# Silu in one ACT pass, and four DVE passes shifted to ACT and POOL, in an eight-core Mamba and FFN layer

## The chip, the cores and the metric

The kernel runs on all 8 cores of one Trainium2 chip. Each core computes one of the 8 sequences by itself; the cores exchange nothing. The metric is the device time of the slowest core, in microseconds. The engines are PE (matrix multiply), DVE (vector), ACT (scalar, activation functions), POOL (GpSimd) and SP, which issues DMAs here; ACT and POOL issue DMAs too, from their own queues, in the order of their instructions.

## The reference

For each sequence x of 4096 steps with 1024 features (cut to what is computed; `silu(v) = v * sigmoid(v)`):

```python
h = layernorm(x) * (1 + ca) + sa
xn = layernorm(h) * gamma + beta
u, res = split(xn @ W_in + b_in)               # 2048 channels each
u = silu(causal_conv4(u) + conv_b)
dt, Bm, Cm = split(u @ W_x)                    # 64, 16, 16
delta = softplus(dt @ W_dt + b_dt)
# for each of 2048 channels and 16 states n:
#   s_t = exp(delta_t * A[n]) * s_(t-1) + delta_t * u_t * B_t[n]
#   y_t = sum_n s_t[n] * C_t[n] + u_t * D
y = y * silu(res)
x = x + ga * (y @ W_out + b_out + h)
q = quant(layernorm(x) * (1 + cb) + sb)        # round(16 v), clipped, / 16
m = relu(quant(q @ quant(w1).T + b1))
out = x + gb * (quant(m) @ quant(w2).T + b2)
```

## The kernel before

Features lie on the partitions (128 at a time), time along the columns. Time is cut into 8 sections of 512 steps (`SEC`), two of which make a scan section of 1024 (`SS`). A small planner, `Ctx`, records every instruction in the queue of its engine and works out the semaphore waits from buffers: an instruction waits for the last writer of what it reads, and for the last writer and all readers of what it writes. A buffer is tracked as a whole, whichever part of it is touched. Each queue is executed strictly in the recorded order. Rotating sets of buffers (`Rot`) hand out their members in turn: `r_small` and `r_f32` have three each, `r_dA`, `r_bt`, `r_h` and `r_wsl` two.

**Start.** Constants, the modulation vector (384 small matmuls) and the preparation of W_in (`prep_weight`), up to about 990 us.

**`phase_a1(s)`, a projection section.** Two halves of 256 columns go through two layer normalizations (`layernorm_stats`: squares on POOL, column sums on PE, Ln and Exp on ACT, two broadcast DMAs). Then 8 waves of 32 matmuls follow (L717), which fill the four banks `PS_W`; each bank is evicted by ACT before PE may start the next wave. Waves 0 to 3 are the u half, 16 tiles: L734 evicts with the bias, DVE puts three halo columns in front (L738), does the convolution in four steps (L743, 749, 755, 761), saves the halo (L766); then L770 (Tanh of half the value) and L773 on DVE, (tanh + 1) * z, which is twice the silu. Waves 4 to 7 are the residual half, 16 tiles: L780 (Tanh) and L785 (Identity), both from PSUM, L790 on DVE multiplies them, and POOL's queue stores the tile into `sres_hbm`. Each takes three members of `r_small`. After each tile `pump(1)` lets pending work emit its next piece. At the end the section's `b_su` is stored in four DMAs from POOL's queue, and 16 matmuls (L809) give dt, B and C. The factor 2 of each doubled silu is taken back further on: 0.5 in `c_Dd`, in L821 to L829, in L893 and in L981.

**`phase_a2(ssec)`, a scan section.** 8 groups of two channel tiles. At a group's start, for each tile: 4 matmuls in all, L881 on DVE, L886 (Exp) and L889 (Ln) on ACT into `b_dl`, two halves per tile, and L893 on DVE: `b_du` = 0.5 * u * delta. Then 16 states times two tiles: L949 on ACT (`dA`, an Exp), L954 on POOL (`bt`), the scan L959 on DVE, the product with C one step later (L913 on DVE for even n, L917 on POOL for odd n), two matmuls that add it up (L922), and `pump(1)`. B and C are broadcast by DMAs from ACT's queue, once for two states.

**`phase_a3_ffn(s)`, a generator.** Output projection (L1026) with its evictions (L1042, 1049, 1055 into `b_x1`), then in two halves the copy `x1bf` (L1066), layer norm and quantization into `b_xq`, then the first FFN layer in 8 waves of 4 tiles: 32 matmuls (L1115), and all four evictions in one piece: L1132 on ACT, L1137 on DVE (rounding and upper limit), L1140 on DVE (lower limit 0, into `b_h2q`). The second layer has 2 waves of 128 matmuls (L1157).

**The order.** Projections of sections 0 to 3 with the preparation of the other weights pumped in (two pieces per tile); scan 0; then three times: two projections (none are left the third time), and a scan with two FFN calls pumped in; the last two FFN calls run alone. An FFN call has some 74 pieces, a scan section 256 pump points, so the two calls fill the first 60% of it.

The loop around the edited lines of the FFN:

```python
for mi in range(4):
    act(... tb <- bank, Identity ...)          # L1132
    dve(... tb2 <- tb ...)                     # L1137
    dve(... b_h2q <- max(tb2, 0) ...)          # L1140
yield
```

## Time and profile before

| | us |
|---|---|
| median of 2 runs | 12,861.68 (12,855.45 to 12,867.9) |
| the profiled execution | 12,846.73 |
| span of its slowest core (core 0) | 12,845.2 |
| spans of the other cores | 12,777.8 to 12,843.9 |
| DVE busy | 6690.9 (52%) |
| POOL busy | 4625.5 (36%) |
| PE busy | 3348.7 (26%) |
| ACT busy | 2457.4 (19%) |

By stage: the start until 990; projections 0 to 3 until 2963; scan 0 until 4917; projections 4 and 5 until 5480; scan 1 until 7490, with FFN work up to about 6700; projections 6 and 7 until 8075; scans 2 and 3 until 12,155, each with FFN work in its first part; the last two FFN calls until 12,845.

The profile lists, for groups of instructions or for single ones, the time of one, and the idle time of the engine just before it with what ended that wait. Busy shares are means over stages with different limits, so a stage's timeline has to be read beside them.

### The profile page before, as it was taken

To read this page: it belongs to the slowest core of one execution; us is meant where nothing else is said; L and a number is where in the kernel's file an instruction comes from. 1 tells how busy PE (TensorE), PEld (TensorE's weight loads), DVE (VectorE), ACT (ScalarE), POOL (GpSimd) and SP (SyncE) were. 2 spreads that over 40 slices of the span, in tenths; PEclk is the share of its full clock that TensorE was granted. 3 is DMA by queue.
4 is the path that set the end of the run, shared out by engine and by line. 5 is a ranking of instruction groups with operands and counts; after the bars stand their busy time and mean duration, and the time that the engine had idled before them with its cause. 6 is when DMAs were issued, how large, how long until landed. Compare 5 with 4: busy or idle time off the path is not lost.

```text
span 12845.2 us, 69083 instructions; the slowest of 8 cores (12777.8 to 12845.2 us)
## 1 busy us (share of the span) xinstructions
PE 3348.7 (26%) x10752; PEld 1122.7 (9%) x10752; DVE 6690.9 (52%) x6816; ACT 2457.4 (19%) x3324; POOL 4625.5 (36%) x2292
## 2 busy tenths in 40 slices
PE   0001211111111113334241123243421234331255
PEld 0000000000000001111010001011100011110022
DVE  1102123224577774366677753566677766667622
ACT  0011211111122222212122222121222121222111
POOL 0000000002466661145456621444466544456500
PEclk9997565555555555667675556576655566665577
DMA  1122212212111111222221112222211223221132
GB/s 50 54 58 52 65 57 53 63 53 62 55 49 48 46 48 52 64 73 90 73 88 46 51 47 61 78 86 77 80 58 49 76 62 98 60 80 48 52 91 86
DMA packets 416777, 815.20 MB, mean 63 GB/s; under 512 B 50896, under 2 KB 240080, under 8 KB 414288
## 3 DMA queue, kind: packets, MB, share of 16 engines
q1 hardware_dynamic: 304336, 460.24, 12.1%
q10 hardware_dynamic: 87552, 274.77, 7.6%
q0 software_dynamic: 24448, 75.78, 1.6%
q14 instruction: 343, 2.81, 0.1%
q8 instruction: 98, 1.61, 0.1%
HBM read 699.17 MB, written 105.12 MB: 63 GB/s over the span
## 4 chain that ended last, share of the span: by engine, by line
DVE 29%; DMA 20%; issue 17%; PE 14%; POOL 11%; ACT 6%; SPq 1%; DVEq 1%; ACTq 0%; POOLq 0%
DVE r_h L959 14%; POOL r_bt L954 9%; DVE r_tmp L913 5%; PE ps L717 4%; PE ps L1115 3%; DMA r_wst<-wmod 3%; PE ps L1026 3%; DMA r_Brep<-bc_hbm 2%; DMA r_wst<-W_in 2%; PE ps L1157 2%; DMA r_rep<-r_statb 2%; DMA r_wsl<-yg_hbm 2%; POOL r_xbf L590 2%; DMA r_wst<-w2T 2%; DMA r_wst<-w1T 1%
## 5 line engine op out<-in xcount | busy, mean ns | idle before, releaser
L959 DVE TENSOR_TENSOR_SCAN r_h<-r_dA,st_h,r_bt 128x1024 f32<-128x1024 bf16 x1024 | 3567.1, 3483 | 1168.6 <-POOL r_bt L954 1094.4
L954 POOL TENSOR_TENSOR r_bt<-b_du,r_Brep 128x1024 bf16<-128x1024 bf16 x1024 | 2878.0, 2819 | 1772.7 <-DVE r_h L959 866.5
L922 PE MATMUL ps<-r_tmp,c_eye 128*128 128x512 bf16 x2048 | 950.1, 564 | 5616.2 <-DVE r_tmp L913 3767.9
L949 ACT ACTIVATE r_dA<-b_dl,c_A 128x1024 bf16<-128x1024 bf16 x1024 | 1164.7, 1145 | 3424.0 <-DVE r_h L959 3358.8
L917 POOL TENSOR_TENSOR r_tmp<-r_h,r_Crep 128x1024 bf16<-128x1024 f32 x512 | 1326.6, 2591 | 1158.5 <-DVE st_h L963 1128.3
L913 DVE TENSOR_TENSOR r_tmp<-r_h,r_Crep 128x1024 bf16<-128x1024 f32 x512 | 1044.0, 2039 | 27.6 <-issue 4.7
L717 PE MATMUL ps<-b_xn,r_wsl 128*128 128x512 bf16 x2048 | 614.4, 464 | 1616.3 <-DMA r_wsl<-win_bf 1155.3
L137 POOL DMA_DIRECT2D sres_hbm<-r_small x128 | 69.6, 544 | 2339.9 <-DVE r_small L790 1395.4
L922 PEld LDWEIGHTS ps<-r_tmp,c_eye 128*128 128x128 bf16 x2048 | 154.9, 103 | 6325.7 <-issue 6280.7
L590 POOL TENSOR_TENSOR r_xbf<-r_xbf 128x256 bf16<-128x256 bf16 x256 | 154.3, 637 | 1515.9 <-DVE r_xbf L658 1132.4
L1115 PE MATMUL ps<-b_xq,r_wsl 128*128 128x512 bf16 x2048 | 583.8, 443 | 108.8 <-ACT r_f L1132 59.3
L1157 PE MATMUL ps<-b_h2q,r_wsl 128*128 128x512 bf16 x2048 | 533.0, 420 | 29.5 <-ACT r_f L1174 10.2
L1026 PE MATMUL ps<-r_wsl 128*128 128x512 bf16 x1024 | 357.4, 525 | 277.3 <-DMA r_wsl<-yg_hbm 276.4
L790 DVE SCALAR_TENSOR_TENSOR r_small<-r_small 128x512 bf16<-128x512 bf16 x128 | 88.6, 692 | 629.7 <-ACT r_small L785 481.4
L717 PEld LDWEIGHTS ps<-b_xn,r_wsl 128*128 128x128 bf16 x2048 | 231.0, 114 | 1999.6 <-issue 1859.3
L563 DVE TENSOR_SCALAR r_wst<-r_wst 128x256 f32<-128x256 f32 x256 | 100.2, 391 | 580.4 <-ACT r_wst L559 580.4
L1132 ACT ACTIVATE r_f<-ps,c_b1m 128x512 f32<-128x512 f32 x256 | 168.9, 685 | 819.2 <-PE ps L1115 681.8
L487 DVE CAST r_wsl<-r_wst 128x128 bf16<-128x128 f32 x384 | 87.1, 227 | 402.8 <-DMA r_wst<-wmod 382.8
L559 ACT ACTIVATE r_wst<-r_wst,c_cst 128x256 f32<-128x256 f32 x256 | 129.2, 505 | 846.2 <-DMA r_wst<-w2T 470.2
L599 PE MATMUL ps<-r_xbf,c_ones 128*1 128x256 bf16 x256 | 59.7, 413 | 807.4 <-DVE r_xbf L658 707.0
L1115 PEld LDWEIGHTS ps<-b_xq,r_wsl 128*128 128x128 bf16 x2048 | 228.3, 112 | 470.8 <-issue 321.6
L137 POOL DMA_DIRECT2D outT<-r_f x64 | 36.6, 571 | 641.7 <-DVE r_f L1179 632.0
(114 smaller groups left out, 3943.6 us busy)
## 6 DMA issues: line engine op xcount, KB each, us to landing
r_Brep<-bc_hbm ACTq DMA_DIRECT2D x256, 512.0 KB, 3.9
r_Crep<-bc_hbm ACTq DMA_DIRECT2D x256, 512.0 KB, 5.0
r_wsl<-win_bf SPq DMA_DIRECT2D x128, 512.0 KB, 4.0
r_wsl<-w1q_bf SPq DMA_DIRECT2D x128, 512.0 KB, 3.7
r_wsl<-w2q_bf SPq DMA_DIRECT2D x128, 512.0 KB, 3.7
r_wsl<-wout_bf SPq DMA_DIRECT2D x64, 512.0 KB, 3.7
r_wsl<-yg_hbm SPq DMA_DIRECT2D x64, 512.0 KB, 4.5
r_wst<-wmod SPq DMA_DIRECT2D x384, 64.0 KB, 1.9
```

Of the source, the lines that this page charges most:

```text
L590: pool(lambda e, k=k: e.tensor_tensor(sq_buf.ap[:, k * width:(k + 1) * width], src_bf.ap[:, col0(k):col0(k) + width], src_bf.ap[:, col0(k) ...
L717: tok = pe(lambda e, k=k, ko=ko, mi=mi, bank=bank, wb=wb: e.matmul(bank.ap[:, 0:SEC], wb.ap[:, ko + mi * 128:ko + (mi + 1) * 128], b_xn.ap ...
L913: dve(lambda e, hb=hb, tmp=tmp, Crep=Crep, no=no: e.tensor_tensor(tmp.ap[:], hb.ap[:], Crep.ap[:, no:no + SS], OP.mult), reads=(hb, Crep), ...
L917: pool(lambda e, hb=hb, tmp=tmp, Crep=Crep, no=no: e.tensor_tensor(tmp.ap[:], hb.ap[:], Crep.ap[:, no:no + SS], OP.mult), reads=(hb, Crep) ...
L922: pe(lambda e, bank=bank, tmp=tmp, hh=hh, pn=pn: e.matmul(bank.ap[:, 0:512], c_eye.ap[:], tmp.ap[:, hh * 512:(hh + 1) * 512], start=(pn == ...
L949: act(lambda e, gi=gi, idx=idx, dA=dA: e.activation(dA.ap[:], b_dl.ap[:, gi * SS:(gi + 1) * SS], AF.Exp, scale=c_A.ap[:, idx:idx + 1]), re ...
L954: pool(lambda e, gi=gi, bt=bt, Brep=Brep, no=no: e.tensor_tensor(bt.ap[:], b_du.ap[:, gi * SS:(gi + 1) * SS], Brep.ap[:, no:no + SS], OP.m ...
L959: dve(lambda e, dA=dA, bt=bt, hb=hb, idx=idx: e.tensor_tensor_scan(hb.ap[:], dA.ap[:], bt.ap[:], st_h.ap[:, idx:idx + 1], op0=OP.mult, op1 ...
L1026: yg=ygc: e.matmul(bank.ap[:, 0:SEC], w.ap[:, ko + mi * 128:ko + (mi + 1) * 128], yg.ap[:, ko:ko + SEC], start=(k == 0), stop=(k == G - 1)),
L1115: hc=hc: e.matmul(bank.ap[:, 0:HC], wb.ap[:, ko + mi * 128:ko + (mi + 1) * 128], b_xq.ap[:, k * SEC + hc * HC:k * SEC + (hc + 1) * HC], st ...
L1132: act(lambda e, m=m, hc=hc, bank=bank, tb=tb: e.activation(tb.ap[:, 0:HC], bank.ap[:, 0:HC], AF.Identity, scale=1.0 / 64.0, bias=c_b1m.ap[ ...
L1157: w2s=w2cur: e.matmul(bank.ap[:, 0:HC], w2s.ap[:, ko + mi * 128:ko + (mi + 1) * 128], b_h2q.ap[:, k * HC:(k + 1) * HC], start=(k == 0), st ...
```

## The change

- `phase_a1`, u half: L770 and L773 become one ACT pass with Silu, straight into `b_su`.
- `phase_a1`, residual half: L780, L785 and L790 become one ACT pass with Silu and bias; the tile takes one member of `r_small` instead of three.
- The factors 0.5 that made up for the doubled values become 1.0 or go.
- `b_du` is now a product on POOL instead of one on DVE.
- The copy `x1bf` goes from DVE to POOL.
- The lower limit 0 of the first FFN layer's result goes from DVE (`max`) to ACT (Relu).

```diff
-            c_Dd.ap[:, g * 128:(g + 1) * 128], w.ap[:, 0:128], 0.5, None, op0=OP.mult),
+            c_Dd.ap[:, g * 128:(g + 1) * 128], w.ap[:, 0:128], 1.0, None, op0=OP.mult),
...
-                    tzb = r_f32.get()
-                    act(lambda e, zb=zb, tzb=tzb: e.activation(
-                        tzb.ap[:, 0:SEC], zb.ap[:, 0:SEC], AF.Tanh, scale=0.5),
-                        reads=(zb,), writes=(tzb,))
-                    dve(lambda e, g=g, zb=zb, tzb=tzb: e.scalar_tensor_tensor(
-                        b_su.ap[:, g * SEC:(g + 1) * SEC], tzb.ap[:, 0:SEC], 1.0,
-                        zb.ap[:, 0:SEC], op0=OP.add, op1=OP.mult),
-                        reads=(tzb, zb), writes=(b_su,))
+                    act(lambda e, g=g, zb=zb: e.activation(
+                        b_su.ap[:, g * SEC:(g + 1) * SEC], zb.ap[:, 0:SEC],
+                        AF.Silu), reads=(zb,), writes=(b_su,))
                 else:
                     rti = m - G
-                    tr = r_small.get()
-                    act(... tr <- bank, AF.Tanh, scale=0.5, bias=c_bir_h ...)
-                    rsb = r_small.get()
-                    act(... rsb <- bank, AF.Identity, bias=c_bir ...)
-                    srt = r_small.get()
-                    dve(... srt <- (tr + 1) * rsb ...)
+                    srt = r_small.get()
+                    act(lambda e, rti=rti, bank=bank, srt=srt: e.activation(
+                        srt.ap[:, 0:SEC], bank.ap[:, 0:SEC], AF.Silu,
+                        bias=c_bir.ap[:, rti:rti + 1]),
+                        reads=(bank, c_bir), writes=(srt,))
                     dma_gp(sres_hbm[...], srt.ap[:, 0:SEC], reads=(srt,), ...)
...
-                dve(lambda e, gi=gi, sug=sug: e.scalar_tensor_tensor(
-                    b_du.ap[:, gi * SS:(gi + 1) * SS], sug.ap[:], 0.5,
-                    b_dl.ap[:, gi * SS:(gi + 1) * SS], op0=OP.mult, op1=OP.mult),
+                pool(lambda e, gi=gi, sug=sug: e.tensor_tensor(
+                    b_du.ap[:, gi * SS:(gi + 1) * SS], sug.ap[:],
+                    b_dl.ap[:, gi * SS:(gi + 1) * SS], OP.mult),
                     reads=(sug, b_dl), writes=(b_du,))
...
-            dve(lambda e, hq=hq, x1bf=x1bf: e.tensor_copy(
+            pool(lambda e, hq=hq, x1bf=x1bf: e.tensor_copy(
...
-                    dve(lambda e, m=m, hc=hc, tb2=tb2: e.tensor_scalar(
+                    act(lambda e, m=m, hc=hc, tb2=tb2: e.activation(
                         b_h2q.ap[:, m * HC:(m + 1) * HC], tb2.ap[:, 0:HC],
-                        0.0, None, op0=OP.max), reads=(tb2,), writes=(b_h2q,))
+                        AF.Relu), reads=(tb2,), writes=(b_h2q,))
```

## Rows read from the trace of the kernel before

**Rows 1.** Busy us by stage: PE, PEld, DVE, ACT, POOL; clock, DMA share, GB/s.

```profile
4917.00:5480.00 563.00, 203.53 (x666) 75.25 (x666) 211.52 (x407) 135.68 (x216) 74.92 (x100) 0.62 0.22 60
5480.00:6700.00 1220.00, 454.05 (x1506) 163.17 (x1507) 782.55 (x687) 255.85 (x312) 552.20 (x259) 0.66 0.26 79
...
12349.00:12410.00 61.00, 45.35 (x193) 18.30 (x192) 19.40 (x48) 15.84 (x24) 0.00 (x0) 1.00 0.36 104
```

**Rows 2.** Groups by line: busy us, mean ns of one, idle before and its releasers.

```profile
L959 DVE TENSOR_TENSOR_SCAN r_h<-r_dA,st_h,r_bt 128x1024 f32<-128x1024 bf16 x1024 | 3567.1, 3483 | 1168.6 <-POOL r_bt L954 1094.4 <-ACT r_dA L949 22.2 <-DVE r_tmp L913 0.9
L954 POOL TENSOR_TENSOR r_bt<-b_du,r_Brep 128x1024 bf16<-128x1024 bf16 x1024 | 2878.0, 2819 | 1772.7 <-DVE r_h L959 866.5 <-DMA r_Brep<-bc_hbm 857.5 <-DVE r_f L1049 23.8
...
L1132 ACT ACTIVATE r_f<-ps,c_b1m 128x512 f32<-128x512 f32 x256 | 168.9, 685 | 819.2 <-PE ps L1115 681.8 <-DVE b_h2q L1140 137.5
...
L770 ACT ACT_TABLE_LOAD x8 | 10.3, 1283 | 27.7 <-DVE st_halo L766 27.7
```

**Rows 3.** Timeline, a residual wave: start us, us, engine, line, [idle before <-releaser].

```profile
5091.34 0.69 ACT L780 ACTIVATE r_small<-ps,c_bir_h 128x512 bf16<-128x512 f32 x1 [9.51 <-PE ps L717]
...
5096.56 0.69 DVE L790 SCALAR_TENSOR_TENSOR r_small<-r_small 128x512 bf16<-128x512 bf16 x1 [3.02 <-DMA sres_hbm<-r_small]
...
5102.38 0.59 PE L717 MATMUL ps<-b_xn,r_wsl 128*128 128x512 bf16 x1 [3.04 <-ACT r_small L785]
```

**Rows 4.** Critical chain, residual waves of section 4: start us, us, what.

```profile
5062.56 8.64 PE ps L717 x29
...
5124.08 8.60 PE ps L717 x29
```

**Rows 5.** Timeline, a tile of the u half, no preparation.

```profile
5003.38 0.63 ACT L770 ACTIVATE r_f<-r_small 128x512 f32<-128x512 bf16 x1 [3.45 <-DVE st_halo L766]
5003.92 0.67 ACT L734 ACTIVATE r_uraw<-ps,c_biu 128x512 bf16<-128x512 f32 x1
...
5004.80 0.16 DVE L738 COPY r_uraw<-st_halo 128x3 bf16<-128x3 bf16 x1
```

**Rows 6.** Timeline, a tile of the u half, with preparation pumped in.

```profile
1663.63 0.49 ACT L559 ACTIVATE r_wst<-r_wst,c_cst 128x256 f32<-128x256 f32 x1
...
1664.51 0.28 DVE L563 TENSOR_SCALAR r_wst<-r_wst 128x256 f32<-128x256 f32 x1
```

**Rows 7.** Timeline, a first-layer block in the tail.

```profile
12369.57 1.26 ACT L1132 ACTIVATE r_f<-ps,c_b1m 128x512 f32<-128x512 f32 x2 [6.77 <-PE ps L1115]
12370.36 0.43 DVE L1137 TENSOR_SCALAR r_f<-r_f 128x512 f32<-128x512 f32 x1 [6.50 <-ACT r_f L1132]
...
12373.12 6.42 PE L1115 MATMUL ps<-b_xq,r_wsl 128*128 128x512 bf16 x29 [0.49 <-ACT r_f L1132]
```

**Rows 8.** Timeline, a first-layer block in scan section 1, DVE free.

```profile
5803.20 1.27 ACT L1132 ACTIVATE r_f<-ps,c_b1m 128x512 f32<-128x512 f32 x2 [12.69 <-PE ps L1115]
...
5806.51 1.14 ACT L949 ACTIVATE r_dA<-b_dl,c_A 128x1024 bf16<-128x1024 bf16 x1
...
5807.81 2.35 DVE L959 TENSOR_TENSOR_SCAN r_h<-r_dA,st_h,r_bt 128x1024 f32<-128x1024 bf16 x1
```

**Rows 9.** Timeline, a block in scan section 1, POOL at work.

```profile
5844.14 1.26 ACT L1132 ACTIVATE r_f<-ps,c_b1m 128x512 f32<-128x512 f32 x2 [10.71 <-PE ps L1115]
...
5851.26 2.35 DVE L959 TENSOR_TENSOR_SCAN r_h<-r_dA,st_h,r_bt 128x1024 f32<-128x1024 bf16 x1
```

**Rows 10.** Timeline, the start of a group in scan section 0.

```profile
3820.54 1.22 DVE L893 SCALAR_TENSOR_TENSOR b_du<-r_sug,b_dl 128x1024 bf16<-128x1024 bf16 x1 [2.13 <-ACT b_dl L889]
...
3823.24 0.63 ACT L889 ACTIVATE b_dl<-r_f 128x512 bf16<-128x512 f32 x1
...
3828.92 4.18 POOL L954 TENSOR_TENSOR r_bt<-b_du,r_Brep 128x1024 bf16<-128x1024 bf16 x2 [9.54 <-DMA r_Brep<-bc_hbm]
```

**Rows 11.** Timeline, the copy `x1bf` and the squares in the tail.

```profile
12275.21 0.69 DVE L1066 COPY r_xbf<-b_x 128x2048 bf16<-128x2048 bf16 x1
12276.06 4.83 POOL L590 TENSOR_TENSOR r_xbf<-r_xbf 128x256 bf16<-128x256 bf16 x8 [116.14 <-DVE r_xbf L1066]
```

More of the change, by code:

```diff
@@ L821, in phase_a1 @@
         act(lambda e: e.activation(dtb.ap[0:64, half * SEC:(half + 1) * SEC],
-                                   bank.ap[0:64, 0:SEC], AF.Identity, scale=0.5),
+                                   bank.ap[0:64, 0:SEC], AF.Identity),
             reads=(bank,), writes=(dtb,) if half == 1 else (),
@@ L825, in phase_a1 @@
         act(lambda e: e.activation(Bsb.ap[0:16, half * SEC:(half + 1) * SEC],
-                                   bank.ap[64:80, 0:SEC], AF.Identity, scale=0.5),
+                                   bank.ap[64:80, 0:SEC], AF.Identity),
             reads=(bank,), writes=(Bsb,) if half == 1 else (),
@@ L829, in phase_a1 @@
         act(lambda e: e.activation(Csb.ap[0:16, half * SEC:(half + 1) * SEC],
-                                   bank.ap[96:112, 0:SEC], AF.Identity, scale=0.5),
+                                   bank.ap[96:112, 0:SEC], AF.Identity),
             reads=(bank,), writes=(Csb,) if half == 1 else (),
@@ L982, in phase_a2 @@
                         yv.ap[:, hh * 512:(hh + 1) * 512], bank.ap[:, 0:512],
-                        AF.Identity, scale=0.5),
+                        AF.Identity),
                         reads=(bank,), writes=(yv,) if hh == 1 else (),
```

10 lines of the change are left out of this document (removed).

## The prediction

> **What bounds the kernel now.** I first read the busy time by stage [rows 1]. No engine is full anywhere. In the selective scan the vector engine (DVE) is the busiest: 783 of 1220 us where the feed-forward block (FFN) is pumped in between. In the projection stages without weight preparation (4917 to 5480) DVE is busy 212 of 563 us and PE 204: those are chains of waits. So a busy total moved from DVE to ACT proves nothing; each edit has to be priced in the chain in which it stands. The groups by line [rows 2] give the counts: 1024 scans, 256 first-layer evictions (64 blocks of four tiles, two FFN calls of eight blocks in the tail and six in the scans, so 16 and 48), and 8 table loads before Tanh. After that I read single tiles in the timeline, each for the queue order and what ended each wait.
>
> **Silu in place of Tanh, residual half, stages without preparation.** In a wave PE fills four banks and waits until ACT has read all four. Now tile 0 is evicted from 5091.34 on, PE starts again at 5102.38 [rows 3]: 11.0 us. The pace is not ACT's: with three `r_small` buffers taken per tile, the product always lands in the same buffer, and L790 waits for the store of the tile before ("DMA sres_hbm"), 3.7 us per tile. With one buffer per tile the first three tiles wait for nothing; the fourth waits for the store of the first: 0.69 (Silu, as L780) + 3.0 (from the end of L790 at 5093.54 to the next one at 5096.56) + 0.69 + 0.1 = 4.5 us. The critical chain has PE restarting at 5062.56 and, three waves later, at 5124.08 [rows 4]: 61.5 us, 20.5 a wave. Each gives 11.0 - 4.5 = 6.5 us, three in a call and four such calls: 78 us. The fourth wave's stores end earlier by 3 x 3.0 us less what is above, some 8.5 us, and the next section's squares stand behind them in POOL's queue: 17 us for two calls; before a scan that is given back, since b_du now stands behind the stores too. **-95 us.** If the store went on pacing every tile (0.69 + 3.0 = 3.7 us each, as now), nothing would come: bound 0.
>
> **The same, u half.** Removing L773 (0.69 us) looks like 128 x 0.69. But the next tile's first DVE work (L738, 5004.80) needs L734, which stands behind the activation in ACT's queue and ends at 5004.59 [rows 5]. So 0.1 us per tile is left; taken as nothing (at most 0.69 x 48 = 33). Where weight preparation runs in between, the load, L559, L563, L566, store and next load are one chain, and L563 starts behind L773 at 1664.51 though L559 ended at 1664.12 [rows 6]: 0.29 us a tile after a wait of 0.1, 48 tiles in three calls, 14 us. In a residual wave there, one ACT pass (0.58) and L790's delay of L563 (0.29) leave this chain once: 0.87 us x 12, and 0.58 x 4 in the call whose pieces need no DVE: 13 us. **-27 us.**
>
> **Relu on ACT.** This is the costly edit. ACT's queue is strict in its order: L1132(0), relu(0), L1132(1), and so on, and relu(i) needs L1137(i) from DVE. The four evictions, which now run ahead of DVE, become one chain. Per tile: 0.69 + 0.10 + 0.43 (L1137) + 0.09 + 0.54 (start to start of two ACT passes, 5003.38 to 5003.92 in [rows 5]) = 1.85 us. Relu itself is no row of before; its bounds are 0.63 (ACT from SBUF, L770) and 0.69 (from PSUM); I take 0.63. In the tail PE restarts when the fourth is evicted: 12369.57 to 12373.12 now [rows 7], 3.40 to the end of the pass; afterwards 3 x 1.85 + 0.69 = 6.24. +2.84 x 16 = **+45 us**.
>
> In the scans the block holds more. Behind it in ACT's queue stand the next `dA` (L949) and the issue of the B and C loads, and the next scan waits for them: scan at 5807.81, 4.61 us after the first eviction [rows 8]; ACT is what releases it. Afterwards relu(3) starts at 3 x 1.85 + 0.69 + 0.10 + 0.43 + 0.09 = 6.86, dA at 7.40, and the scan at 8.71: +4.1 us. Of the 48 blocks 33 are of this kind or wait for the B load behind it (36 less three at a group's end): 33 x 4.1 = 137, and 3 x 2 = 6. In the other 12 POOL is at work as the block begins and slows L1137 and L1140 (scan at 5851.26, 7.1 us after 5844.14 [rows 9]); one of the two slowed passes leaves, and I work out +2.75: 33. **+176 us.** The lower bound is a relu hidden after all (below); the upper 4.3 in all 48, 206.
>
> **b_du on POOL.** At the start of each group of 2 x 16 scans: L893 on DVE holds back L881 of the second tile, and this edit seems to free it. But `b_dl` is tracked as one buffer: the second L889 has to wait until the first product has read it, now on POOL. Now L893 starts at 3820.54 and the next L889 at 3823.24 [rows 10]. On POOL the product takes 2.1 us (half of the pair L954 at 3828.92), the next L889 can start at 3822.75: 0.49 us earlier, 29 times. **-14 us**; the second product is done before the B load lands. Contention bounds it above: L954's mean is 2.82 and the scan's 3.48 against 2.35 alone [rows 2, 8], so POOL and DVE slow each other. At twice 2.1 the term is +1.6 x 29 = +46. Behind a late b_du in POOL's queue stand the first `bt` of the group, and the scan behind them. The Trainium skill (GPSIMD Engine Reference, Specifications) has POOL share its SBUF interfaces with DVE, contended by DVE work in a two-port mode or with two SBUF inputs. By that rule L881, which reads PSUM, would not slow the product, and the sum keeps -14; without it it is +46, which makes 13,002.
>
> **x1bf on POOL.** L1066 takes 0.69 on DVE, then eight squares on POOL 4.83 [rows 11]. A POOL copy of 2048 columns has no row: it lies between 0.69 and 4.83 (the same columns, squared in eight pieces). I take 2.1, the time of one L954, which reads as many elements (2 x 1024) [rows 10]. In the tail it is on the path: +1.4 x 4 = **+6 us**. In the scans POOL can start it while DVE still scans (2.35 alone, [rows 8]), where L1066 had to wait its turn: 2.35 + 0.69 - 2.1 = 0.9 us less, 12 times, **-11 us** (bounds 12 x (4.83 - 3.04) = +21 and 12 x -2.35 = -28). The scale factors that go from 0.5 to 1.0 cost nothing: the same instructions with other constants.
>
> **Sum.** -95 - 27 + 45 + 176 - 14 + 6 - 11 = +80 us. The profiled execution took 12,846.7 us (span 12,845.2), so 12,927; the median of the runs is 15 above it: 12,942, rounded to **12,940 us**, +0.6%.
>
> PE's clock could add either sign: the waves of the tail have a granted clock of 1.00, those of the residual half a mean of 0.62, a mix of 1.2 and 2.4 GHz [rows 1], and 29 matmuls take 6.42 us in the one [rows 7] and 8.6 in the other [rows 4]. The pauses between them become alike (6.2 and 4.5 us, from 3.4 and 11.0). If the clock falls in the tail, that is +2.2 x 14 = +31; if it stays up in the others, 2.2 x 16 = -35. I leave them as cancelling.
>
> **Rivals.**
> - *Relu is off the path* (12,639). ACT is busy in only 256 of 1220 us there [rows 1], so the pass hides, and the scans' blocks get 4 x 0.43 us shorter: 12,942 - 176 - 45 - 48 x 1.7 = 12,639, -1.7%. For it speaks the share; against it the queue order, and dA, which starts 1.3 us ahead of the scan and takes 1.14 [rows 8]. 8 in 100.
> - *The stores keep the pace of the residual half* (13,037): 0 of 95. For it speaks that the store's wait is what ends last now; against it that three buffers allow one tile per 3.7 / 3 = 1.2 us. 10 in 100, part of the gain lost included.
> - *POOL's new work collides with DVE* (13,002): the product at 4.2 us. For it the long means above, against it that DVE's work of that moment is L881 alone. 12 in 100.
> - *Table swaps, the slower side.* If Relu and Identity are not held together with Exp, Ln and Silu, ACT loads a table each time (1.28 us, [rows 2]): two per scan block, 48 x 2 x 1.28 = 123, and two per u tile, 128 x 2 x 1.28 = 329: 12,942 + 452 = 13,394, +4%. It passes 2% from (257 - 80) / 1.28 = 138 loads on. Against it: Identity alternates with Tanh at 8 loads in 256 passes. Silu and Relu are seen nowhere. 6 in 100. The Trainium skill (ScalarE: Activation LUTs, Table sets) says that relu and identity are in every set; by that the loads stay at 17 to 18 and the time at 12,942. No run here shows it yet.
> - *The forecast*: 12,855 to 13,030 by its bounds; 60 in 100. Something unseen, either side: 4.
>
> **Numbers.** 12,845 to 13,040 leaves out the hidden relu, the swaps and a little of the rest: 8 in 10 inside. A change under about 2% (257 us) is what I call the same: 0.85. Over 2% slower: the swaps, and large contention, 0.10. Over 2% faster: the better half of the hidden relu, 0.05.
>
> **What the profile will show.** PE restarts 14 us apart in residual waves, and L790's wait for the store is gone; ACT's table loads stay near 18; tail blocks need 6.2 us for four evictions; DVE waits about 4 us more for dA after each block; L773's removal leaves the u tiles' pace at 4.7 us. The prediction is wrong if dA is ready in time, if scans' mean length moves from 3.48 us, or if a load stands before each relu.

## The result, and the profile after

| | before | after |
|---|---|---|
| median, us | 12,855.21 (12,840.63 to 12,867.9, 6 runs) | 13,025.24 (12,997.34 to 13,031.44, 7 runs) |
| ratio to before | | 1.0128, 95% interval 1.0116 to 1.014 |
| the profiled execution, us | 12,846.73 | 13,002.13 |
| span of core 0 / core 6 | 12,845.2 / 12,843.9 | 12,998.9 / 13,000.6 |
| busy us: DVE, ACT | 6690.9, 2457.4 | 6359.2, 2524.0 |
| busy us: POOL, PE | 4625.5, 3348.7 | 4805.9, 3396.3 |

The change made the kernel 170 us slower (+1.3%). The forecast was 12,940 us, +80 on the time before. DVE lost 332 us of work and the end came later all the same. By stage, on cores 0 and 6 of the two profiled executions, and on the mean of all eight cores (all profile lines below are of core 0, the slowest core before):

| stage | forecast | measured, core 0 / core 6 | mean of the 8 cores |
|---|---|---|---|
| start | 0 | -14.5 / -29.9 | -11.2 |
| projections 0 to 3 | -27 | -8.8 / -12.5 | -11.0 |
| scan 0 | -3 | +8.4 / +2.6 | +3.9 |
| projections 4 to 7 | -95 | -76.9 / -69.1 | -75.6 |
| scans 1 to 3 | +155 | +165.7 / +195.6 | +185.1 |
| tail | +51 | +79.8 / +70.0 | +76.7 |

No edit gives the start other work (one scale factor there has another value); on cores 0 and 6 of the kernels below it lies between 977 and 1028 us, so that stage of a single core says nothing below some 30 us. Where small differences matter, the text below goes by the mean of the eight cores. (The start ends where the first projection section begins, a scan section runs from its first scan to its last, and what lies between is projections or tail.)

Busy time, clock and DMA by stretch of the kernel after, in the columns of [rows 1]: projections 4 and 5, the first part of scan 1, and five first-layer blocks of the tail.

```profile
4854.00:5403.00 549.00, 196.91 (x676) 74.76 (x676) 159.41 (x369) 120.28 (x196) 72.54 (x113) 0.63 0.25 66
5403.20:6640.00 1236.80, 450.52 (x1456) 160.11 (x1456) 724.21 (x596) 283.18 (x367) 566.61 (x259) 0.65 0.25 75
12420.49:12498.00 77.51, 49.43 (x160) 17.94 (x160) 8.55 (x20) 24.68 (x41) 0.00 (x0) 0.78 0.23 68
```

The second row and its counterpart in [rows 1] do not start at the same point of scan 1. Taken from its first scan to its last, scan 1 has 1354 us of DVE work where it had 1400, and lasts 2077 us where it lasted 2019. In the tail PE's granted clock has gone from 1.00 to 0.78. The groups by line of the kernel after, in the columns of [rows 2]:

```profile
L945 DVE TENSOR_TENSOR_SCAN r_h<-r_dA,st_h,r_bt 128x1024 f32<-128x1024 bf16 x1024 | 3565.9, 3482 | 1406.4 <-POOL r_bt L940 1266.1 <-ACT r_dA L935 92.1 <-DVE r_tmp L899 1.4
...
L1118 ACT ACTIVATE r_f<-ps,c_b1m 128x512 f32<-128x512 f32 x256 | 172.5, 674 | 685.7 <-PE ps L1101 672.5 <-PE ps L908 13.1
...
L1126 ACT ACTIVATE b_h2q<-r_f 128x512 bf16<-128x512 f32 x256 | 161.1, 629 | 256.0 <-DVE r_f L1123 256.0
...
L879 POOL TENSOR_TENSOR b_du<-r_sug,b_dl 128x1024 bf16<-128x1024 bf16 x64 | 135.4, 2116 | 101.6 <-ACT b_dl L875 97.7 <-ACT r_f L872 3.8
...
L769 ACT ACT_TABLE_LOAD x8 | 10.3, 1283 | 29.0 <-DVE st_halo L766 29.0
```

Relu (L1126) costs ACT 161 us of passes and 256 us of waiting for DVE's L1123, 1.0 us a pass. The scan is as long as it was (3482 ns against 3483), but its wait for dA has grown from 22.2 to 92.1 us. Its wait for bt has grown too, from 1094 to 1266 us, but that is not Relu's: it is 1080 in the kernel with Relu alone (e2 below) and 1260 without Relu (e1), and it comes with b_du on POOL (1235 in f2, against 1075 in f1), where the scans got no longer by it. Table loads are 8, 6, 3 and 1, as before. The Trainium skill (ScalarE: Activation LUTs, Table sets) says that relu and identity are in every set; by that the count was to stay, and it did, with no load before any Relu. It names no set for Silu; here Silu comes with 8 loads where Tanh had 8.

The same page of the Trainium skill (Rules for kernel authors) sends relu and max to VectorE for its rate on bf16. The rows, whose input is f32, agree in direction: 629 ns a pass on ACT, and 508 ns on the mean for the same pass on DVE (in e1_relu_dve below). That is 256 x 0.12 = 31 us of passes, and the loss was some 270 us: nearly all of it is in the waiting, which the next lines show. A first-layer block of the tail in the timeline of the kernel after (the one before: [rows 7]):

```profile
12451.18 0.69 ACT L1118 ACTIVATE r_f<-ps,c_b1m 128x512 f32<-128x512 f32 x1 [6.90 <-PE ps L1101]
...
12452.04 0.43 DVE L1123 TENSOR_SCALAR r_f<-r_f 128x512 f32<-128x512 f32 x1 [8.54 <-ACT r_f L1118]
12452.61 0.63 ACT L1126 ACTIVATE b_h2q<-r_f 128x512 bf16<-128x512 f32 x1 [0.75 <-DVE r_f L1123]
12453.15 0.67 ACT L1118 ACTIVATE r_f<-ps,c_b1m 128x512 f32<-128x512 f32 x1
...
12457.87 9.14 PE L1101 MATMUL ps<-b_xq,r_wsl 128*128 128x512 bf16 x29 [1.58 <-ACT r_f L1118]
```

Eviction, DVE's pass and Relu are one chain of 1.97 us a tile, four evictions take 6.55 us (3.40 before), and then the same 29 matmuls take 9.14 us that took 6.42 in [rows 7]. The prediction had priced that second loss, and struck it out against a gain elsewhere. A block in scan 1 with DVE free (before: [rows 8]):

```profile
5754.87 0.69 ACT L1118 ACTIVATE r_f<-ps,c_b1m 128x512 f32<-128x512 f32 x1 [12.90 <-PE ps L1101]
...
5762.05 0.63 ACT L1126 ACTIVATE b_h2q<-r_f 128x512 bf16<-128x512 f32 x1 [0.75 <-DVE r_f L1123]
...
5762.58 1.13 ACT L935 ACTIVATE r_dA<-b_dl,c_A 128x1024 bf16<-128x1024 bf16 x1
...
5763.88 2.35 DVE L945 TENSOR_TENSOR_SCAN r_h<-r_dA,st_h,r_bt 128x1024 f32<-128x1024 bf16 x1 [1.99 <-ACT r_dA L935]
```

The scan starts 9.01 us after the first eviction, where it was 4.61; the forecast was 8.71. Only 1.99 us of this are the wait for dA that the prediction wanted to see; the rest is DVE's idle time inside the block, before each L1123. Over the 192 passes of L1137 (after: L1123) in the scans that idle time went from 83 to 293 us, and the wait for dA grew by 70; less the 97 us of L1140's passes that left DVE this is 183 us, about what the stage lost. Over all 48 blocks in the scans the way from the first eviction to the next scan went from 8.98 to 12.89 us on the mean (core 6: 8.80 to 12.86).

A residual wave of section 4 (before: [rows 3]):

```profile
5071.13 1.84 ACT L775 ACTIVATE r_small<-ps,c_bir 128x512 bf16<-128x512 f32 x3 [8.91 <-PE ps L717]
...
5075.37 0.69 ACT L775 ACTIVATE r_small<-ps,c_bir 128x512 bf16<-128x512 f32 x1 [2.40 <-DMA sres_hbm<-r_small]
5075.88 0.54 POOL L137 DMA_DIRECT2D sres_hbm<-r_small  x1 [2.92 <-DMA sres_hbm<-r_small]
5076.20 8.11 PE L717 MATMUL ps<-b_xn,r_wsl 128*128 128x512 bf16 x29 [2.71 <-ACT r_small L775]
```

Three tiles go at once and the fourth waits for a store, as forecast: PE's full run starts 5.07 us after the first eviction (11.04 before). The first two gaps between waves are 13.9 and 13.4 us, but the third is 17.5 (13.8, 13.7 and 16.6 on the mean of four calls and eight cores; before 20.1, 20.0 and 21.2).

### The profile page after: what moved, and what is told of

Read it like the earlier page. It is cut to its first block, busy times and chain, and to the rows that moved or that the text cites. A ratio compares the mean times of both kernels' runs of the same rounds, so it can differ in the third digit from the quotient of the medians.

```text
span 13000.6 us, 67758 instructions; the slowest of 8 cores (12938.1 to 13000.6 us)
## 1 busy us (share of the span) xinstructions
PE 3396.3 (26%) x10752; PEld 1135.5 (9%) x10752; DVE 6359.2 (49%) x6224; ACT 2524.0 (19%) x3452; POOL 4805.9 (37%) x2372
## 4 chain that ended last, share of the span: by engine, by line
DVE 28%; DMA 20%; issue 16%; PE 13%; POOL 12%; ACT 8%; SPq 1%; DVEq 1%; ACTq 0%; POOLq 0%
DVE r_h L945 14%; POOL r_bt L940 9%; DVE r_tmp L899 5%; PE ps L717 4%; DMA r_wst<-wmod 3%; PE ps L1101 3%; PE ps L1012 2%; DMA r_Brep<-bc_hbm 2%; PE ps L1143 2%; DMA r_wst<-W_in 2%; DMA r_rep<-r_statb 2%; DMA r_wsl<-yg_hbm 2%; DMA r_wst<-w2T 2%; POOL r_xbf L590 2%; DMA r_wst<-w1T 2%
## 5 line engine op out<-in xcount | busy, mean ns | idle before, releaser
L945 DVE TENSOR_TENSOR_SCAN r_h<-r_dA,st_h,r_bt 128x1024 f32<-128x1024 bf16 x1024 | 3565.9, 3482 | 1396.8 <-POOL r_bt L940 1256.4
L1101 PE MATMUL ps<-b_xq,r_wsl 128*128 128x512 bf16 x2048 | 644.7, 478 | 195.6 <-ACT r_f L1118 145.8
L1123 DVE TENSOR_SCALAR r_f<-r_f 128x512 f32<-128x512 f32 x256 | 130.1, 508 | 513.8 <-ACT r_f L1118 513.7
```

Source lines behind the costliest of these rows:

```text
L945: dve(lambda e, dA=dA, bt=bt, hb=hb, idx=idx: e.tensor_tensor_scan(hb.ap[:], dA.ap[:], bt.ap[:], st_h.ap[:, idx:idx + 1], op0=OP.mult, op1 ...
L1101: hc=hc: e.matmul(bank.ap[:, 0:HC], wb.ap[:, ko + mi * 128:ko + (mi + 1) * 128], b_xq.ap[:, k * SEC + hc * HC:k * SEC + (hc + 1) * HC], st ...
```

## The experiments

All times are medians; each ratio is to the kernel before, run beside it on the same chip.

### Relu undone, and Relu alone

e1_relu_dve is the changed kernel with this undone, and e2_relu_act_only the kernel before with this made:

```diff
-                    dve(lambda e, m=m, hc=hc, tb2=tb2: e.tensor_scalar(
+                    act(lambda e, m=m, hc=hc, tb2=tb2: e.activation(
                         b_h2q.ap[:, m * HC:(m + 1) * HC], tb2.ap[:, 0:HC],
-                        0.0, None, op0=OP.max), reads=(tb2,), writes=(b_h2q,))
+                        AF.Relu), reads=(tb2,), writes=(b_h2q,))
```

> The changed kernel with one edit undone: the max with 0 of the FFN's first layer is again a DVE pass, all else stays. Theory (Relu stands in ACT's queue between the evictions and costs what the stages show: about +190 us in the scans and +75 in the tail): 13,025 - 265 = 12,760 us, ratio 0.993 to the kernel before; four evictions of a tail block back at 3.4 us, their matmuls' granted clock back at 1.00, first eviction to next scan back at 9.0 us on the mean. Rival (the scans got longer through POOL's new work, b_du and x1bf): the scans keep their +60 us each, only the tail falls by 70, 12,950 us, ratio 1.007.

> The kernel before with one edit made: the max with 0 of the FFN's first layer as Relu on ACT. Theory (the prices add): 12,855 + 265 = 13,120 us, ratio 1.021; the three mixed scans +63 us each, the tail +75. Rival (Relu costs that much only together with Silu or with POOL's new work): less than +120 us, ratio under 1.010.

Measured: e1 12,757.76 us, ratio 0.9918 (0.9899 to 0.9937); e2 13,139.52 us, ratio 1.0217 (1.0197 to 1.0237). The prices add. In e2 the tail is 71.9 / 67.9 us longer (core 0 / core 6) and scans 1 to 3 together 164 / 217, with no other edit in the kernel; in e1 the wait of the scan for dA is back at 20.5 us, tail evictions take 3.40 us and the mean way to the next scan is 8.77. So Relu on ACT costs some 270 us by itself, and the rest of the change was worth about -112. On the mean of eight cores scans 1 to 3 last 6067 us in e1, 6069 in the kernel before and 6254 in the changed one, so the rival that POOL's work was behind the longer scans falls.

### The same passes on ACT, one tile later

e4_relu_one_behind keeps all 256 Relus on ACT and changes their place in the queue:

```diff
-                    tb2 = r_f32.get()
-                    dve(... tb2 <- tb ...)
-                    act(... b_h2q <- Relu(tb2) ...)
+                    dve(... tb <- tb ...)
+                    if late is not None:
+                        late()
+                    late = lambda m=m, tb=tb: act(... b_h2q <- Relu(tb) ...)
+                late()
```

> The changed kernel with Relu still on ACT, 256 passes as before, but issued one tile late: eviction 0, eviction 1, Relu 0, eviction 2, Relu 1, eviction 3, Relu 2, Relu 3; the DVE pass writes its own tile, so that one f32 buffer a tile is enough. ACT does the same work and waits less. Theory (the cost is the wait of ACT's queue for DVE, not ACT's passes): the next dA starts at 4.5 us after the first eviction in place of 7.4, +1.2 us for each of 48 blocks against the kernel before, some +45 in the scans; in the tail the four evictions take about 3.6 us, PE's clock stays up and the tail is within 10 us of the kernel before. 13,025 - 145 - 65 = 12,815 us, ratio 0.997. Rival (the passes themselves cost, or Relu disturbs DVE through the port or PE's pauses): 12,950 or more, ratio 1.007 or more.

Measured: 12,806.69 us, ratio 0.9958 (0.9944 to 0.9973). The start of one block in scan 1 and the dA behind it, and the tail's clock over seven blocks, in the columns of [rows 1]:

```profile
5757.65 1.27 ACT L1119 ACTIVATE r_f<-ps,c_b1m 128x512 f32<-128x512 f32 x2 [12.47 <-PE ps L1101]
5758.96 0.63 ACT L1128 ACTIVATE b_h2q<-r_f 128x512 bf16<-128x512 f32 x1
...
5762.48 1.13 ACT L935 ACTIVATE r_dA<-b_dl,c_A 128x1024 bf16<-128x1024 bf16 x1
```

```profile
12290.15:12365.34 75.19, 55.08 (x220) 22.07 (x224) 11.96 (x28) 33.03 (x56) 0.00 (x0) 0.95 0.34 98
```

dA starts 4.83 us after the first eviction in place of 7.71, with the same number of passes on ACT. In the tail four evictions take 3.66 us, the clock is at 0.95, and the stage is +1.3 / -4.7 us to before. Of the 267 us between the changed kernel and e1, issuing Relu late is therefore worth some 219 (13,025 to 12,807) and the passes 49 (12,807 to 12,758); with each kernel taken to the kernel before on its own chip it is 233 and 49. So the passes were the small part and the wait the large one. The edit also has a tile take one f32 buffer in place of two; no run separates that from the order.

### A pause without a Relu

g1_pause is the kernel before with evictions repeated in the tail:

```diff
+                    for _ in range({NSEC - 2: (1, 1, 1, 0), NSEC - 1: (2, 2, 1, 1)}
+                                   .get(s, (0, 0, 0, 0))[mi]):
+                        act(... the same eviction again ...)
```

> The kernel before, with no edit of the change, but with evictions repeated in the tail's first layer: three more of the same passes a block in the first call (one for each of tiles 0, 1 and 2), six more in the second. Nothing is computed otherwise. It makes PE's pause longer without a Relu and without anything behind Relu. A pass more takes 0.54 us, so four evictions should take about 5.0 us in the first call and 6.6 in the second, against 3.4. Theory (the part of the tail's loss that the chain doesn't explain, some 2 us a block, is PE's clock, which falls when the pause is long): blocks 15.3 us apart in the second call, not 13.4, with the matmuls' granted clock well under 1.00; in the first call 11.8 if the clock holds, up to 13.8 if it falls there too. Rival (the rest is Relu's own: its port, or the load of slabs that comes late when b_h2q is written late): 11.8 and 13.4 us, clock 1.00. Tail +26 + 26 us or so by the rival, +26 + 42 by the theory.

Measured: 12,915.02 us, ratio 1.0044 (1.003 to 1.0058); the tail is 67.0 / 59.7 us longer. The busy table of six blocks in each of the two calls, in the columns of [rows 1], and the full run of one block of the first call in the timeline:

```profile
12329.94:12411.87 81.93, 59.79 (x188) 21.41 (x192) 19.94 (x48) 26.89 (x43) 0.00 (x0) 0.75 0.26 77
12691.83:12789.90 98.07, 61.93 (x188) 21.77 (x192) 20.49 (x48) 39.38 (x60) 0.00 (x0) 0.72 0.22 65
```

```profile
12361.58 9.12 PE L1115 MATMUL ps<-b_xq,r_wsl 128*128 128x512 bf16 x30 [0.77 <-ACT r_f L1138]
```

In the first call four evictions took 4.76 us and the blocks came 13.65 us apart; with the old clock it would be 10.17 + (4.76 - 3.40) = 11.53. In the second they took 7.1 us with the last repeated pass, and the blocks came 16.3 apart on the mean, where 10.17 + 3.7 = 13.9. So 2.1 and 2.4 us a block are PE running slower, without a Relu anywhere, and in the changed kernel it is 15.4 - (10.17 + 3.15) = 2.1. The theory holds, and the clock had fallen at the shorter pause already, which I had left open. (The pauses missed their aim a little: 4.76 and 7.1 us for the expected 5.0 and 6.6, and the blocks of the second call came 16.3 us apart for the expected 15.3.)

The kernel before was not free of this either. Its first tail call, seven gaps between blocks, and the last of them alone, with four evictions in 3.40 us as in the others:

```profile
12349.22:12423.17 73.95, 55.77 (x224) 22.06 (x224) 22.64 (x56) 18.48 (x28) 0.00 (x0) 0.95 0.35 100
12410.26:12423.17 12.91, 10.49 (x32) 3.76 (x32) 3.23 (x8) 2.64 (x4) 0.00 (x0) 0.74 0.27 80
```

That block lasted 12.91 us where the others lasted 10.17. The row in [rows 1] is a stretch without such a block. Over the eight cores of the kernel before, 8 of 16 tail calls have a gap below a clock of 0.97, and in e4 15 of 16.

### The Silu edit, whole and by halves

e3_silu_only and f1_silu_again are one kernel: the Silu edit with its scale factors, and Relu, b_du and x1bf on DVE. Without the factor 0.5, b_du is there a plain product in place of a scaled one:

```diff
-                pool(lambda e, gi=gi, sug=sug: e.tensor_tensor(
+                dve(lambda e, gi=gi, sug=sug: e.tensor_tensor(
                     b_du.ap[:, gi * SS:(gi + 1) * SS], sug.ap[:],
                     b_dl.ap[:, gi * SS:(gi + 1) * SS], OP.mult),
```

> The kernel before with the Silu edit alone, both halves, with the scale factors that belong to it; Relu, b_du and x1bf stay on DVE. Theory (the gain of the projection stages is Silu's, -9 us in calls 0 to 3, -36 in calls 4 and 5, -41 in calls 6 and 7, and the scans are left as they were): 12,855 - 86 = 12,770 us, ratio 0.993. My forecast's terms gave -122, 12,733. Rival (the earlier stages' gain is given back at the first scan or was the POOL edits'): 12,820 or more, ratio 0.997 or more.

> The Silu edit alone once more (the same kernel as e3_silu_only), as the one to which the three kernels beside it are compared: 12,731 us, ratio 0.990 if the first figure holds; 0.993 or more if part of it was chance.

Measured: 12,731.12 us, ratio 0.9896 (0.9873 to 0.9919), and 12,723.82 us, ratio 0.9893 (0.9879 to 0.9907). Projections 4 to 7 gave 88.8, 90.8 (core 0) and 77.8, 79.5 us (core 6); projections 0 to 3 gave 22.5 and 26.3 (core 0), 39.2 and 25.0 us (core 6). Both kernels came out at the terms of the prediction (12,733) and not at the theory of e3 (12,770), which had taken only 9 us for projections 0 to 3, from the changed kernel. Two kernels with one half each (the residual half keeps the scaled b_du; the u half has the plain one, which belongs to it):

> The kernel before with Silu in the residual half alone; the u half has Tanh and its DVE product, b_du is the scaled product of 1.23 us. Theory (the gain of the Silu edit is the pause of the residual waves): waves 14, 14 and 17 us apart, calls 4 to 7 -85 us, 12,765 us, ratio 0.993; the rest of f1_silu_again's 130 us, some 45, is the u half and the shorter b_du (28 group starts x 0.7 = 20, four scan starts). Rival (the u half carries half of it, as its ACT pass and DVE product are 128 too): ratio 0.996 or more.

> The kernel before with Silu in the u half alone, and with b_du as the plain product on DVE (0.69 us), which belongs to it. Theory: the u waves without preparation stay 24 us apart, since L734 keeps its place in ACT's queue, and 3 x 16 tiles with preparation give 0.3 us each; with 28 x 0.7 at the group starts: -34 us, ratio 0.997. Rival (L773 and L769's DVE product are on the path of a tile): 128 x 0.5 more, -98 us, ratio 0.992.

Measured: g2 12,736.1 us, ratio 0.9907 (0.9894 to 0.9921); g3 12,803.33 us, ratio 0.9958 (0.9945 to 0.9972). Both came out faster than their theories (12,765 and -34 us); g2's rival falls, and g3 lies between its theory and its rival. The residual half has all of the gain of projections 4 to 7 (87.6 / 84.4 us; the u half 7.3 there on core 0 and nothing on core 6). The u half with b_du gives 53 us by the medians, of which the group starts give some 13: the 15 that stand free of FFN work take 24.6 us on the mean and not 25.05, and there are 28. The halves add up to 173 us and the whole gives 130. In the projections they do add (on the mean of eight cores 13 + 12 us in projections 0 to 3 and 84 + 1 in 4 to 7, for 23 and 84 in f1); the difference lies in the scans and in the start, where the mean of a kernel's eight cores moves by 10 to 20 us from kernel to kernel. No run here settles it further.

The b_du line in f1_silu_again, in the columns of [rows 2], against L893, which took DVE 1.22 us in [rows 10]:

```profile
L879 DVE TENSOR_TENSOR b_du<-r_sug,b_dl 128x1024 bf16<-128x1024 bf16 x64 | 44.3, 692 | 146.4 <-ACT b_dl L875 142.7 <-DMA r_sug<-su_hbm 3.6
```

0.69 us in place of 1.23 (and 2.12 on POOL), for the same elements in the same type: here the scaled product took DVE 1.8 times the plain one.

### b_du and x1bf on POOL, each by itself

f2_silu_bdu_pool and f3_silu_x1bf_pool are f1_silu_again with one pass moved back to POOL each:

```diff
# f2
-                dve(lambda e, gi=gi, sug=sug: e.tensor_tensor(
+                pool(lambda e, gi=gi, sug=sug: e.tensor_tensor(
# f3
-            dve(lambda e, hq=hq, x1bf=x1bf: e.tensor_copy(
+            pool(lambda e, hq=hq, x1bf=x1bf: e.tensor_copy(
```

> The Silu edit and b_du on POOL; x1bf and Relu stay on DVE. In e3_silu_only b_du is a plain product on DVE, 0.69 us against 1.23 before. Theory (b_du on POOL stands behind the section's stores in POOL's queue, so the way from the last projection wave to the scan takes 34 to 36 us in place of 30 to 31, four times, and at the starts of the groups POOL and the short DVE product come out alike): +17 us to f1_silu_again, ratio 0.991. Rival (my forecast: the product on POOL gives 0.5 us at each of 28 starts, and nothing before a scan): -14 us. Third (POOL's new work slows the scans): scans' stages +40 or more.

> The Silu edit and x1bf's copy on POOL; b_du and Relu stay on DVE. Theory (the copy takes 1.9 to 3.9 us on POOL against 0.69): tail +6, scans between -11 and +21; together within 20 us of f1_silu_again, ratio 0.990 to 0.991. Rival (POOL's queue is the bound of the scan, as the scan waits for bt 1,094 us, and twelve copies hold back the bt behind them): +40 us, ratio 0.993.

Measured: f2 12,751.46 us, ratio 0.9914 (0.9901 to 0.9927), 28 us above f1; f3 12,726.99 us, ratio 0.9896 (0.9879 to 0.9912), 3 us above it. POOL's timeline before scan 1, first in f1_silu_again, then in f2_silu_bdu_pool:

```profile
5377.78 0.75 POOL L137 DMA_DIRECT2D su_hbm<-b_su  x1 [3.11 <-DMA su_hbm<-b_su]
...
5379.56 4.19 POOL L940 TENSOR_TENSOR r_bt<-b_du,r_Brep 128x1024 bf16<-128x1024 bf16 x2
```

```profile
5369.78 0.75 POOL L137 DMA_DIRECT2D su_hbm<-b_su  x1 [3.23 <-DMA su_hbm<-b_su]
...
5371.55 2.13 POOL L879 TENSOR_TENSOR b_du<-r_sug,b_dl 128x1024 bf16<-128x1024 bf16 x1
5375.84 2.12 POOL L879 TENSOR_TENSOR b_du<-r_sug,b_dl 128x1024 bf16<-128x1024 bf16 x1 [2.17 <-ACT b_dl L875]
5380.21 4.19 POOL L940 TENSOR_TENSOR r_bt<-b_du,r_Brep 128x1024 bf16<-128x1024 bf16 x2 [2.25 <-DMA r_Brep<-bc_hbm]
```

On DVE the product is made while POOL still issues its stores, and bt follows them 1.8 us behind; on POOL it stands behind the stores, and bt comes 10.4 us behind them. From the last residual wave to the scan it is 30.7 and 30.2 us (scans 1 and 2) in f1, 34.8 and 36.1 in f2. At the free group starts both have 24.3 to 24.4 us on the mean. So the edit's gain there is the plain product's, wherever it runs, and what POOL adds is a loss of 4 to 6 us at scan 1 and 2 (4.4 at scan 0), 14 us in all. The 28 us of the medians are uncertain by some 20: on the mean of eight cores f2 is 8 us longer in the start, which has the same work, 10 and 9 in the projections and 8 us shorter in scans 1 to 3. So the traces show about half of the 28. The theory (+17, from the way to the scan) fits, and both rivals fall. x1bf costs nothing that can be measured.

The four prices, each to the kernel before or to f1: Silu with the plain b_du -130, b_du on POOL +28, x1bf on POOL +3, Relu on ACT +270, together +171. The change measured +170. That the two agree to 1 us is luck, since each small price is uncertain by some 20 us. By the mean of eight cores and without the start, the four are -110, +14, -6 and +279 (Relu from e2; +265 from e1 to the changed kernel), together 164 to 178, and the change is +179.

### What paces the residual waves

f4_silu_ring4 is f1_silu_again with one more buffer; h1_stores_apart is f4_silu_ring4 with stores that do not wait for each other:

```diff
# f4
-    r_small = sbrot("r_small", 3, [128, SEC], BF16)
+    r_small = sbrot("r_small", 4, [128, SEC], BF16)
# h1, in dma(); APART names the trackers of su and sres
-            waits.extend(b.ready)
+            if b.name not in self.APART or b.readers:
+                waits.extend(b.ready)
             waits.extend(b.readers)
...
         for b in writes:
+            if b.name in self.APART and not b.readers:
+                b.ready = [t for t in b.ready if t.sem != tok.sem] + [tok]
+                continue
             b.ready = [tok]
```

> The Silu edit with four r_small buffers in place of three, so that the fourth tile of a residual wave doesn't wait for the store of the first. Theory (that wait is what ends the pause of PE in the waves without preparation: the fourth eviction starts 4.2 us after the first, 7 to 8 in the third wave, when the next call's x is loaded, against 1.73 without a wait): waves 11.4 us apart in place of 13.9, 13.7 and 17, the wait of L775 for the store gone, 4 calls x (2.5 + 2.4 + 5.5 + 1.8) = 49 us less, in the waves with preparation nothing: 12,682 us, ratio 0.986. Rival (the pause is replaced by the load of the next slab, which starts only when a buffer is free): the waves stay at 13 us or more and less than 15 us comes of it.

> f4_silu_ring4 with one more edit: the stores of sres and su, which write rows of their own, no longer wait for one another. In f4_silu_ring4 the residual waves came 10.9, 13.3 and 16.8 us apart and not 11.4 each, and each store in POOL's queue starts only when the one before it has landed (idle before it 2.1 to 3.2 us, by the DMA of the store before), also the four of su behind the last wave, 3.9 us apart. Theory (it is this chain of stores, four per wave at 2.7 to 3.3 us, that sets the pace of the waves and holds POOL up before the next call's squares and the scan's first products): waves 11 us apart, 4 x (2.3 + 5.5) = 31 us; the next call's squares 10 us earlier, five times; the scan's start 6 us earlier, four times: 12,686 - 105 = 12,580 us, ratio 0.979. Rival (the stores are paced by the DMA engines, which have slabs and the next x to load as well): the waves stay at 13 and 17 us, less than 25 us comes of it, 12,665 us or more, ratio 0.985.

Measured: f4 12,686.29 us, ratio 0.9867 (0.9854 to 0.9881), 37 us (some 15 either way) of the expected 49. In projections 4 to 7, where all of the 49 was to come from, the mean of eight cores shows 19. In section 4 its waves came 10.9, 13.2 and 16.8 us apart, for the 11.4 expected of each. So only the first gap went as the theory had it. The timeline of f4, ACT and POOL in the third gap:

```profile
5068.07 1.84 ACT L775 ACTIVATE r_small<-ps,c_bir 128x512 bf16<-128x512 f32 x3 [8.46 <-PE ps L717]
5074.79 0.69 ACT L775 ACTIVATE r_small<-ps,c_bir 128x512 bf16<-128x512 f32 x1 [4.88 <-DMA sres_hbm<-r_small]
```

```profile
5064.94 0.54 POOL L137 DMA_DIRECT2D sres_hbm<-r_small  x1 [2.23 <-DMA sres_hbm<-r_small]
5069.60 0.54 POOL L137 DMA_DIRECT2D sres_hbm<-r_small  x1 [4.12 <-ACT r_small L775]
5075.23 0.80 POOL L137 DMA_DIRECT2D sres_hbm<-r_small  x1 [5.09 <-DMA sres_hbm<-r_small]
```

The call's 16 stores were issued from 5045.19 to 5094.78, 3.3 us a step, and those of the second wave end at 5069.60, after the third wave's first eviction. The fourth tile of the third wave therefore still waits for a store of the wave before. It is a chain: all stores of a section go to one tracked tensor, so that each waits until the one before it has landed, although they write different rows.

h1 takes that chain away: 12,588.12 us, ratio 0.98 (0.9786 to 0.9815), 98 us below f4 against 105 expected. It is the fastest kernel here, 262 us below the kernel before that ran beside it. Its timeline, POOL and PE, and the busy table of three residual waves, in the columns of [rows 1]:

```profile
5066.02 2.27 POOL L140 DMA_DIRECT2D sres_hbm<-r_small  x4 [6.92 <-ACT r_small L781]
...
5080.94 2.99 POOL L140 DMA_DIRECT2D su_hbm<-b_su  x4 [1.77 <-issue]
5083.95 4.80 POOL L596 TENSOR_TENSOR r_xbf<-r_xbf 128x256 bf16<-128x256 bf16 x8
```

```profile
5058.11 6.42 PE L723 MATMUL ps<-b_xn,r_wsl 128*128 128x512 bf16 x28 [0.20 <-ACT r_small L781]
...
5067.31 8.11 PE L723 MATMUL ps<-b_xn,r_wsl 128*128 128x512 bf16 x28 [0.20 <-ACT r_small L781]
```

```profile
5044.70:5075.60 30.90, 25.91 (x94) 10.03 (x96) 1.23 (x1) 7.23 (x12) 6.49 (x12) 0.89 0.54 170
```

The stores of a wave are issued back to back, the waves come 10.9, 9.2 and 10.9 us apart, the next call's squares start 8.3 us after the last wave's first eviction (24.6 in f4), and from there to scans 1 and 2 it is 21.2 and 21.5 us (30.6 and 33.6 in f4). On the mean of eight cores, f4 to h1, the gaps give 40 us in the four calls, the two junctions to a next call 34 and the two to a scan 20; that is 94, all of what projections 4 to 7 got shorter (94.5). The rival of the DMA engines falls. Of the three gaps of a call the middle one ran at the high clock (28 matmuls in 6.42 us, and 8.11 in the one behind it).

## Why the prediction was off by 90 us

The sign and the range held (13,025 lies 15 us inside the upper bound of 13,040), and so did the mechanism of the largest term. The size did not: +170 against +80. Step by step:

- **Relu in the scans: +176, measured about +190.** Right. The queue order, dA behind the block and the 4.1 us were as worked out (4.40 in the block shown, 3.9 and 4.1 on the mean). The chain is 1.97 us a tile and not 1.85, for each hand-over between ACT and DVE was a little longer than assumed. The sign that was to show it, 4 us more of waiting for dA after each block, came as 1.5 us for dA and the rest inside the block. (The term's parts, 33 x 4.1 + 6 + 33, add up to 174 and not 176.) The rival of a hidden Relu falls, by the scan's wait for dA and by e2.
- **Relu in the tail: +45, measured +70 to +80, of which x1bf has little.** The pause was right (3.15 us a block against 2.84, 50 us in 16 blocks). The step that failed is "I leave them as cancelling": the fall of PE's clock was priced at +31, nearly what it was (2.1 us x 14 = 29; 26 net on core 0, as the kernel before had one slow block there), and struck out against a gain of 35 in the residual waves of which some 8 came. There 29 matmuls take 8.5 us on the mean of the twelve gaps of core 0 (8.1 to 8.9), where they took 9.1, and the granted clock only rose from 0.67 to 0.77. Two opposite effects of equal size do not cancel if each has its own condition: the pause of the tail had doubled, while that of the residual waves was still 5 us in the first two gaps. The gain exists: h1 shows it, at a pause of 2.6 us, but in one gap of three.
- **Residual half: -95, measured -69 to -77.** The three gaps of a call gave 16.8, 16.7, 17.8 and 20.3 us on core 0, 72 in all against 78 (69 on the mean of eight cores). The first two gaps went as worked out (6.3 us each, for 6.5) and the third did not (4.6). The junction to the next call gave 4 us (28.2 to 24.1, 26.5 to 22.3) and not 8.5, twice. The step that failed is "three buffers allow one tile per 3.7 / 3 = 1.2 us": the store of one tile waits for the landing of the store before it, so the chain of stores runs at about 3.3 us a tile whatever the buffers, and with waves 14 us apart it had become nearly as long as the wave. f4 and h1 show this.
- **The junction to a scan: nothing, measured +0.3, +0.7 and +1.7 us on core 0.** Right as a sum, and for the reason given: Silu alone gives 3 to 4 us there (35.0 to 30.7, 33.5 to 30.2 in f1), and b_du behind the stores takes them back (f2). I treated that as a limit of the Silu edit; it was a cost of the b_du edit, 14 us in the traces and 28 by the medians.
- **b_du at the group starts: -14, measured some -16 to -19** (at the 15 free ones 0.63 us less on core 0, 0.74 on core 6 and 0.56 on the mean of eight cores, and there are 28). The next L889 was to start 0.49 us earlier; it starts 2.20 us after the product in place of 2.70. The collision with DVE did not come: L879 takes 2.12 us. What the step missed is that DVE would have been as good, with a product of 0.69 us.

The kernel after at the start of a group, against [rows 10]:

```profile
3809.89 2.11 POOL L879 TENSOR_TENSOR b_du<-r_sug,b_dl 128x1024 bf16<-128x1024 bf16 x1 [1.86 <-ACT b_dl L875]
3812.09 0.63 ACT L875 ACTIVATE b_dl<-r_f 128x512 bf16<-128x512 f32 x1 [1.96 <-POOL b_du L879]
```

- **x1bf: +6 and -11, measured +3 in all** (f3). The copy takes 1.9 to 2.0 us as assumed where POOL has it alone, and 3.8 to 3.9 in six of the twelve cases within the scans, which used up the gain there.
- **u half without preparation: nothing.** Right: the waves stay 24 us apart (24.1 and 24.0).
- **Stages with preparation: -27.** On single cores the changed kernel shows -9 and -12, e3 and f1 between -22 and -39, and e1, which has the same Silu edit, -10 and -8. The mean of eight cores orders this: -21 to -31 in the five kernels with the whole Silu edit and b_du on DVE (e3, f1, f3, f4, h1), and -10 to -14 in the four with b_du on POOL (the changed kernel, e1, e4, f2). So the term itself was right, and b_du took some 10 us of it back. Of these 10 only 2 to 4 are seen on the way to scan 0; the cause of the rest stays open.

By the table of the stages (mean of eight cores) the misses are the scans 1 to 3 (+30: Relu's 187 to 203 for 176, and x1bf's 11 that did not come), the tail (+26: the clock), projections 4 to 7 (+19: the chain of stores), projections 0 to 3 and scan 0 (+23: b_du on POOL, in part), and the start the other way (-11), which is chance. Together they make 87 of the 90 us.

## What to carry to other kernels

A pass that is moved to an idle engine is priced by what stands behind it in that engine's queue, and by who now has to hand over to whom: eviction, DVE and Relu became one chain, and issuing the Relu one tile later, with one buffer a tile, won back four fifths of the loss with the same number of passes. When a step takes a pause away or makes one longer, price PE's clock for each stretch by itself and keep both figures in the sum. Once a wait for a buffer is gone, look at the stores behind it: four that each wait for the last one's landing set a pace of their own, even though they write different rows.

## What the runs showed of the hardware

- A longer pause of PE went with a lower granted clock in the tail, although single matmuls run within the pause. With 3.40 us for the four evictions a call's clock was 0.93 to 1.00, with 3.66 it was 0.91 to 1.00, with 4.76 it was 0.75 to 0.77, with 6.55 it was 0.78 and with 7.1 it was 0.73. At 3.40 most blocks kept their 10.17 us, and in half of the calls one or two took 11.2 to 12.9; at 3.66 (10.33 us) nearly every call had such blocks. The two levels are 2.4 and 1.2 GHz, and a block of 32 matmuls paid 2.1 to 2.7 us for it. The pause alone does not decide it: the residual waves of h1 have only 2.6 us and ran at the high clock in one gap of three, while the tail mostly stayed there at 3.40. What else tells the two apart, no run here shows.
- A scaled product of 128x1024 bf16 took DVE 1.23 us, and a plain one 0.69. The Trainium skill (VectorE: DVE Perf Modes, the perf-mode tier table) gives tensor_tensor on bf16 a mode of twice the rate. The ratio of these rows, 1.8, fits that if the scaled form runs at the single rate; the table has no entry for it, and no run shows its mode. Folding a factor of 0.5 into a constant, which I had costed at nothing, was worth as much at the group starts as moving the pass to another engine.
- After a store of 128 KB from POOL's queue the next one that depends on it starts 2.1 to 3.4 us later in most cases, and 4 to 6 us later in some, as 5.1 in the lines of f4 above. With the stores apart each lands later (2.5 us after its issue on the median for 2.3 with 128 KB, and 5.3 for 3.5 with the 512 KB of su), but they overlap: four of su took 2.99 us to issue, and what stood behind them came 9 to 16 us earlier (24.6 to 8.3 us for the squares, 30.6 to 21.2 for scan 1, from f4 to h1).
